# Second sequence's attention one turn earlier, and its last normalising and logits ahead of the scattering numbers

**Profile.** The page is one execution under the profiler, slowest core; times in us unless marked ns, Lnnn a source line. Parts: engine busy times, 40 slices in busy tenths (PEclk is TensorE's granted clock), DMA queues, the critical chain, the costliest instruction groups (busy, mean ns, idle before and its releaser), DMA issues.

```text
span 383.1 us, 8476 instructions
## 1 busy us (share of the span) xinstructions
PE 310.5 (81%) x2317; PEld 280.0 (73%) x2317; DVE 225.5 (59%) x829; ACT 140.9 (37%) x407; POOL 214.2 (56%) x209
## 2 busy tenths in 40 slices
PE   1617999999977899998743888999897799799960
PEld 1416988999965788886632776878677699799960
DVE  5781567222473898985695559898847832332213
ACT  2363474434423323222640332323237434344320
POOL 3216477467786856573238287777533277776440
PEclk9999999999989999999985899999999899999995
DMA  7735587667672313132039332313233665977725
GB/s 196 139 140 173 152 245 245 194 191 230 215 238 82 106 52 91 51 92 84 21 133 293 101 95 63 94 59 97 62 104 113 198 197 173 294 236 216 216 64 164
DMA packets 43019, 56.59 MB, mean 148 GB/s; under 512 B 6296, under 2 KB 37280, under 8 KB 42976
## 3 DMA queue, kind: packets, MB, share of 16 engines
q1 hardware_dynamic: 36544, 41.09, 37.0%
q0 software_dynamic: 4992, 10.23, 8.7%
q10 hardware_dynamic: 1440, 4.72, 3.2%
HBM read 44.75 MB, written 11.27 MB: 146 GB/s over the span
## 4 chain that ended last, share of the span: by engine, by line
PE 56%; DVE 13%; POOL 12%; issue 6%; DMA 6%; ACT 4%; SPq 1%; ACTq 0%; POOLq 0%; DVEq 0%
PE bank L594 26%; PE bank L632 13%; PE bank L664 6%; POOL kv L478 5%; POOL xs L445 4%; POOL y_scr L455 3%; PE bank L540 2%; PE bank L645 2%; DVE xn L937 2%; PE bank L616 2%; ACT rows L783 2%; DMA consts_sb<-consts 2%; DVE at_lane L1036 1%; DMA y_scr<-y_sb,row_i 1%; DMA w_up<-in_L_ffn_w_dram 1%
## 5 line engine op out<-in xcount | busy, mean ns | idle before, releaser
L594 PE MATMUL bank<-xs_t,w_up 128*128 x1104 | 153.4, 290 | 13.4 <-issue 9.9
L594 PEld LDWEIGHTS bank<-xs_t,w_up 128*128 128x128 f32 x1104 | 139.4, 199 | 22.1 <-issue 16.3
L455 POOL DMA_INDIRECT y_scr<-y_sb,row_i x92 | 90.9, 988 | 73.5 <-ACT y_sb L810 59.8
L1084 DVE TENSOR_TENSOR hid<-silu,bank 128x384 f32<-128x384 f32 x92 | 50.8, 552 | 89.6 <-PE bank L594 87.1
L445 POOL DMA_INDIRECT xs<-rows_scr,row_from x64 | 63.5, 992 | 39.5 <-issue 23.0
L632 PE MATMUL bank<-w_sb,hid 128*128 x552 | 78.6, 279 | 4.0 <-DVE own L1159 2.0
L632 PEld LDWEIGHTS bank<-w_sb,hid 128*128 128x128 f32 x552 | 69.5, 193 | 6.1 <-issue 5.1
L797 ACT ACTIVATE silu<-bank 128x384 f32<-128x384 f32 x92 | 45.2, 491 | 68.9 <-PE bank L594 66.4
L810 ACT ACTIVATE y_sb<-bank 128x128 f32<-128x128 f32 x92 | 25.5, 277 | 48.7 <-PE bank L632 47.1
L664 PE MATMUL bank<-kv,consts_sb 128*128 128x288 f32 x128 | 37.7, 417 | 4.2 <-POOL kv L478 3.9
L478 POOL TENSOR_TENSOR kv<-qk,v 128x1152 f32<-128x1152 f32 x16 | 34.9, 2181 | 1.6 <-ACT qk L824 1.3
(11 more groups left out here) (111 smaller groups left out, 308.0 us busy)
## 6 DMA issues: line engine op xcount, KB each, us to landing
w_up<-in_L_ffn_w_dram SPq DMA_DIRECT2D x184, 176.0 KB
rows_scr<-rows ACTq DMA_DIRECT2D x8, 512.0 KB, 2.6
back<-y_scr SPq DMA_DIRECT2D x14, 256.0 KB, 3.7
y_scr<-y_sb,row_i POOLq DMA_INDIRECT x92
x_sb<-in_L_attn_x_dram SPq DMA_DIRECT2D x4, 256.0 KB, 4.6
w_sb<-in_L_ffn_w_dram SPq DMA_DIRECT2D x2, 512.0 KB, 8.3
xs<-rows_scr,row_from POOLq DMA_INDIRECT x64, 3.6
out_dram<-x_sb SPq DMA_DIRECT2D x8, 128.0 KB, 2.1
```

Source lines behind the costliest of these rows:

```text
L455: g.indirect_dma_start(y_scr[b], bass.IndirectOffsetOnAxis(ap=row_i[:, b, j:j + 1], axis=0), y_sb[:, b, j, :], None).then_inc(y_out[b], 16)
L594: ins = pe.matmul(up_bank[:, c * P:(c + 1) * P], w_up[:, n % W_RING, w, c * P:(c + 1) * P], xs_t[:, bass.ds(tile[i], 1), :], start=True, s ...
L1084: v.tensor_tensor(hid[:, n % 2, :], silu[:, n % 2, :], UP3[:, 0:HC * P], ALU.mult).then_inc(S["hid_ok"], 1)
```

**Old kernel.**

| | before |
|---|---|
| time, median of 3 runs | 385.61 us (384.52 to 387.76) |
| the profiled execution's own time | 384.99 us |
| its span | 383.1 us |
| PE busy | 310.5 us (81%) |
| DVE busy | 225.5 us (59%) |
| POOL busy | 214.2 us (56%) |
| ACT busy | 140.9 us (37%) |

**Task.**

```python
x = x + 0.5 * ffn(layernorm(x))
x = x + attn(layernorm(x))
x = x + 0.5 * ffn(layernorm(x))

def attn(x):                       # relu(rope(q)), relu(rope(k)), cumulative over tokens
    numerator = einsum('blhd,blhdm->blhm', Q, cumsum(K outer v))
    denominator = einsum('blhd,blhd->blh', Q, cumsum(K))
    return (numerator / (denominator + 1e-6)).reshape(b, l, dim) @ wo

def ffn(x):                        # 8 experts, hidden 352, the best 2 of (softmax + bias)
    scores = softmax(x @ gate_w.T)
    sel = top_k(scores + expert_bias, 2)
    # tokens are sorted by expert and scaled by their scores; each expert computes
    # silu(xe @ w1[e]) * (xe @ w3[e]) @ w2[e]; results are added back by token
```

**Change tried.** The second sequence's attention starts at turn -1 of the second pass, not at turn 0, so each of its stages and of the routing after it lies one turn earlier. In the prologue the last normalising of the second sequence and its logits stand between the steps PLACE_E and PLACE_F of the first sequence's routing. PLACE_F and PLACE_G work out the scattering numbers. The gathers' and scatters' own places are unchanged.

```diff
-SECOND = 0
+SECOND = -1
...
     order += [("logits", 0, 0), ("logits", 0, 1)]
     route(0, CHOOSE_A)
     order += [("normalise", 1, 0)]
-    for step in range(CHOOSE_B, PLACE_G + 1):
+    for step in range(CHOOSE_B, PLACE_E + 1):
         route(0, step)
     order += [("normalise", 1, 1), ("logits", 1, 0), ("logits", 1, 1)]
+    for step in (PLACE_F, PLACE_G):
+        route(0, step)
     route(1, CHOOSE_A)
     fetch(LEAD)
```

**Estimate beforehand.** It took TensorE's order to bound the prologue, and TensorE's low clock, then the attention's chain, the second pass: 385.6 - 1.1 - 0.3 + 0.3 = 384.5 us, 8 times in 10 between 382.2 and 387.0 us.

**Outcome.** The kernel now needs 0.65% less time.

| | before | after |
|---|---|---|
| time, median of 20 runs each | 385.76 us (383.56 to 390.04) | 384.15 us (380.76 to 387.74) |
| ratio to before, undisturbed runs | | 0.9935, 95% interval 0.9909 to 0.996 |
| the profiled execution's own time | 384.99 us | 387.74 us |
| its span | 383.1 us | 385.4 us |
| PE busy | 310.5 us | 317.3 us |

The change makes the kernel 0.65% faster, 0.4 to 0.9% by the interval: 2.5 us of 385.8 us. That ratio leaves out the executions of either kernel that ran over 1.5% longer than its fastest one; by the medians of all 20 the difference is 1.6 us. The profiled execution of after is the longest of its 20 runs, with a mean granted clock of 0.945 where that of before has 0.958. So the two spans say nothing about the change, and I compare stretches between the same two events instead.

What follows compares the result with a forecast made beforehand.

Steps and rivals of the forecast that it cites:

- The prologue: Ahead of the first turn: without TensorE's wait behind the scattering numbers' matmuls, the first "up" matmuls at 36.17 us start 1.1 us sooner.
- its bound: In the prologue: the first transpose of gathered rows, at 32.90 us, comes at most 1.33 us sooner.
- the 2.12 us that I counted: In the prologue: TensorE's wait from 26.00 us, data normalised, to 28.12 us; transposes could begin up to that much sooner.
- the landing of the gathers: In the prologue: the first gather has to land, one reason for taking only 1.1 us off the first "up" matmuls.
- The second attention: Second pass: first projection 2.5 us sooner, 2.2 us returned by a turn after the attention, remaining 0.3 us by a gather.
- the extra plain turn: Second pass: the turn taken out ahead of the attention runs after it instead, at 2.2 us.
- The gather's 0.3 us: Second attention: one more turn with a gather falls among its chunks, where GpSimd is in the chain, costing 0.3 us.
- The other side: Normalising opens TensorE gaps, low clock lasts another turn, attention's chunks lose time to the gather: 387.5 us; slower by over 1%: 0.07.

**Why the prediction was right or wrong.**

The forecast was 384.5 us, 1.1 us below before, with 85% for "within 1%". The kernel takes 384.15 us, and by the ratio it is 2.5 us faster (0.65%, interval 0.4 to 0.9%), by the medians of all executions 1.6 us: inside the range and within 1%, on the side forecast, but larger than forecast. That the time itself was met within 0.4 us says little for the working: one of the two halves was put at nothing, and the range of 382.2 to 387.0 us would have held a change without effect as well.

**Main cause.** Both halves of the change save time. Ahead of the first turn TensorE no longer holds ready transposes and logits behind the scattering numbers' matmuls, and the first SiLU comes 1.0 us sooner. In the second pass the attention's first projection comes 3.3 us sooner, of which the turn that now stands behind the attention takes back 2.1 us. With the prologue's order alone the kernel ran at 0.9968 of before (interval 0.9925 to 1.001, so here the traces carry the claim), with the second attention one turn sooner alone at 0.9958 (0.992 to 0.9996). The product is 0.9926, and the whole measured 0.9935 and, run again, 0.9934, so the halves fit a sum. The earlier attention has the larger share by the point estimates (1.6 us against 1.2 us), and the intervals overlap.

**The prologue: the term was right in size (1.1 us forecast, 1.0 us in the traces), its bound was not.** The forecast said that the first transpose of gathered rows could come 1.33 us sooner at most. It came at 30.80 us, from 32.90 us. Both times are from the start of their spans, and the first index search, ahead of all that was moved, comes at 15.74 us in after and 16.10 us in before; counted from it the transpose came 1.7 us sooner (15.06 us, from 16.80 us). The transposes of normalised rows had waited not only for the 2.12 us that I counted. They can also run while ScalarE still normalises, so they began at 24.63 us rather than at 26.00 us (8.89 us after the search, where the forecast has 9.90 us). What limits the gain is what the forecast named second, the landing of the gathers. In after TensorE waits 1.49 us for the second gathered tile and transposes it at 32.76 us, 17.02 us after the search. In before that was 18.07 us, and the wait there was for ScalarE's copy:

```profile
34.17 0.45 PE L616 MATMUL bank<-consts_sb,xs 128*128 128x128 f32 x1 [0.81 <-ACT xs_t L806]
```

So it comes 1.05 us sooner, and the first "up" matmuls behind it 0.9 us sooner. The Trainium skill, "PSUM — Partial Sum Buffer", section "Engine vs sequencer instructions", says that matmuls "start and complete in program order". The trace of before agrees with that rule: ready transposes stood 2.1 us behind 16 matmuls whose operand wasn't ready, until the list was turned round.

**The second attention: this step failed.** The forecast took 2.5 us ahead of the attention, gave 2.2 us back behind it and the last 0.3 us to one more gather in GpSimd's chain, net nothing.
- Ahead of the attention it was 3.3 us. From SiLU of the pass's turn 0 to the first projection took 7.86 to 7.90 us in three kernels with the old start and 4.56 to 4.59 us in four with the new one. I had let the moved normalising fill part of the turn that was taken out. It doesn't: VectorE does it in time in which it had idled, while TensorE waits for the pass's first weights and works on turn 0.
- Behind the attention the extra plain turn cost 2.1 us (22.65 us to turn 28 on average with the old start, 24.71 us with the new). This term was right.
- The gather's 0.3 us had a wrong premise. Between the first projection and the last `kv` matmuls GpSimd issues 8 gathers with the old start and 8 with the new one, and 9 scatters against 8. The attention took 54.4 us on average with the old start and 54.2 us with the new one. What it gains seems to hang on the clock, though the traces are few: in the one trace of each start with the full clock from the first projection on it took 54.17 and 53.06 us. With a stretch of low clock near its start (a granted clock of 0.57 to 0.77 over the lowest four microseconds) it took 54.46 and 54.47 us with the old start and 54.53 to 54.56 us with the new one.
- The sum, over three traces with the old start and four with the new, is 118.13 us and 116.92 us from turn 0 to turn 28: 1.2 us, where the forecast had none. The timed executions of this half alone say 1.6 us, interval 0.2 to 3.1 us.

**Why the starting turn matters.** My first theory after the result was the clock: the turn taken out was one at 1.2 GHz (2.94 us a turn in before, from 209.17 to 212.11 us), the one put in behind runs at 2.4 GHz (2.2 us). It foresaw no change with the attention started one turn later than before, a fast turn for a fast turn, and the kernel was 1.7 us slower (ratio 1.0043, interval 1.0009 to 1.0076). But the turn put in was not a fast one: TensorE waited 1.1 to 1.2 us twice for VectorE, and the granted clock was 0.71 and 0.86 from 216 to 224 us. The three starting turns also differ in VectorE's idle time before its first product of the pass: 6.24 us when later, 4.18 us in before, 0.59 us after the change. That is a consistent ordering and no more: no run held the clock fixed while moving only VectorE's work, so how much each of the two gives isn't separated.

**The other side.** The slower case asked for TensorE's low clock to last another turn. It partly came: in after, turn 2's "up" matmuls took 2.42 us instead of 1.60 us, with the clock at 0.57 from 220 to 224 us. But the attention's stretch with it is 1.5 us longer than in the one trace with the earlier attention and without it (54.5 against 53.1 us), not by the 3 us that would have reached 387.5 us. With the old start a like stretch went with only 0.3 us more (54.5 against 54.2 us). The row of after with its columns (PE, PEld, DVE, ACT, POOL busy, granted clock, DMA share, GB/s):

```profile
220.00:224.00 4.00, 4.00 (x22) 3.82 (x21) 0.82 (x3) 1.10 (x4) 3.66 (x4) 0.57 0.06 16
```

The Trainium skill, "TensorE: Matmul & The Clock Gate", section "What's actually happening", says that the granted clock is binary. By that, 0.57 over four microseconds is a mix of the two levels, and the trace agrees as far as it goes: twelve "up" matmuls took 2.9 us or 1.4 to 1.6 us, with the sizes between where the change of level falls inside them.

**Open.** Ahead of turn 29 of the second pass, TensorE idled 1.9 to 3.4 us for weights that the sync engine asks for late. Whether part of the earlier attention's gain ends there is not settled. In the traces it looks so: from SiLU of turn 28 to that of turn 30 took 6.68 and 7.39 us with the old start and 8.04 to 8.13 us with the new one, so that from turn 0 to turn 30 the averages are 125.1 and 124.9 us, and 0.2 us is left of the 1.2 us. In two of the three new ones the clock was low there (0.61 and 0.68 from 332 to 336 us); the third, with the full clock, took 124.0 us from turn 0 to turn 30 against 124.6 and 125.6 us. The timed executions, which show 1.6 us, are many and a trace is one, so the gain rests on them. Asking for the weights one turn earlier brought 0.9937 without the earlier attention and 0.9887 with it; the difference, 1.9 us, is too uncertain beside the 1.6 us that the earlier attention gains without that edit.

**What to carry to other kernels.**

Where one list sets the order of every engine, look at a stage boundary for an engine that idles before its first piece of work, and try to start the next stage's preparation there. Here VectorE idled 4.18 us before its first product of the second pass, and the start that used most of that time was the fastest of the three tried; that the idle time is the cause isn't shown. Work whose operands are ready should stand ahead of a matmul whose operand isn't, and the bound on the gain is the next wait, read from the row of the next consumer (here the second gather). When a change is worth under 1%, compare stretches between the same two events in several traces: spans of single executions differed here by more than the change.

**What the runs showed of the hardware that was not expected.**

TensorE's clock differs between executions of the same instructions, by more than the change is worth. Up to the second pass, the kernel with only the second attention sooner has the instructions of before in the same order, yet from SiLU of turn 28 to that of turn 34 of the first pass it took 35.24 us and before took 32.44 us. The kernel with the second attention later, also the same up to there, took 32.55 us. The windows of before, and then of the kernel that took 35.24 us, over the same 8 us (columns: PE, PEld, DVE, ACT, POOL busy with their counts, granted clock, DMA share, GB/s):

```profile
116.00:124.00 8.00, 5.84 (x39) 4.75 (x40) 2.10 (x7) 3.11 (x8) 4.91 (x4) 1.00 0.23 64
```
```profile
116.00:124.00 8.00, 5.83 (x20) 3.98 (x19) 1.65 (x6) 1.98 (x6) 3.34 (x3) 0.50 0.18 53
```

Both had PE busy for 5.8 us; with the granted clock at 0.50, 20 matmuls were done in it and not 39. What set the level lower in the one than in the other isn't shown. The other surprise was not of the chip but of the sync engine's queue: the weights of one turn asked for ahead of the returned rows made the kernel before 2.4 us faster (0.9937), as much as the whole change studied here.
